# The router's eight columns inside the first shared block's gate product, and the routing at places 23 to 27 of each tile

## The chip, the cores and the metric

The kernel runs on one core of one Trainium2 chip. The metric is the device time of one execution in microseconds; lower is better. Five engines take part: TensorE (PE: matrix products; its weight loads are shown as PEld), VectorE (DVE), ScalarE (ACT), GpSimd (POOL), and SyncE (SP), which issues the DMAs. Each engine works through its own list of instructions in order, and semaphores order them against each other.

## The reference

The input x is 2 x 2048 tokens of 128 values. Four layers follow, each with a residual and a layer norm behind it:

```python
x = layernorm(x + linear_attention(x))          # 16 heads, chunks of 128
x = layernorm(x + int8_matmul(x))               # x quantised by its largest value
x = layernorm(x + lstm(x))                      # gates, c = f*c + i*z over time, norm of c
x = layernorm(x + moe(x))
# moe, with x flattened to tokens:
router = x @ Wg                                 # 8 experts
top_logits, idx = top_k(router, 2)
w = 0, at idx: softmax(top_logits)
h = silu(x @ W1[e]) * (x @ W2[e])               # 8 experts of 176 hidden values
y = sum over e of w[t, e] * (h[e] @ W3[e])
y += (silu(x @ Ws1) * (x @ Ws2)) @ Ws3          # shared part, 352 hidden values
```

## The kernel before, in words

**Stages.** The tokens are cut into 8 tiles of 512. The attention of all tiles runs first (up to about 185 us), since the int8 scale needs the largest value of the whole x. A ramp, written out by hand in `ramp`, brings the first two tiles through the later layers (to about 225 us). Then `moe_tile(t)` runs for t = 0 to 7, the last stage of the program.

**A tile.** All hidden values of the moe are cut into 14 blocks of 128 (11 routed, 3 shared, one of these with 96 rows only). They are worked on as j = 0 to 13, the shared ones first. For each block TensorE makes an "up" pair, gate and u, and a "down" product that adds to y. Every product is made as three fp32r products (high x high, high x low, low x high) in `product3`, so a block has 9 matmuls of 512 columns. ScalarE makes silu of the gate and later `hid_hi`, the rounded hidden values; VectorE multiplies (`gu`, `hid`; a shared block needs only `hid`); GpSimd makes the rest of the rounding, `hid_lo` (L1026). `AHEAD` = 3: in round j of tile t TensorE makes up of block j + 3 and down of block j, so rounds 11 to 13 make the up pairs of blocks 0 to 2 of tile t + 1.

**Places.** Between the blocks every engine runs pieces of the earlier layers for later tiles. `recur(t + 2, ...)` is the int8 layer and the LSTM of tile t + 2, `quantise(t + 3, ...)` the rounding for the int8 layer, and `emit(t + 1, ...)` the end of the LSTM layer and the routing of tile t + 1. Each piece has a place from 0 to 27: in round j every engine calls them with 2j at the round's start and with 2j + 1 at its end, so the numbers fix where on each engine an instruction stands. On TensorE up and down of the round lie between the two; on VectorE the products of block j + 3; on ScalarE silu of block j + 3 and `hid_hi` of block j + 2; on GpSimd `hid_lo` of block j + 2.

**The routing of tile t + 1, before.** TensorE turns x3 (place 15), ScalarE and VectorE make its two roundings `x3T_hi` and `x3T_lo` (16, 17). At 18.5, between up and down of round 9, TensorE makes the router's logits from them, four times two matmuls (L1959, L1961) with 128 tokens as weights and 16 or 8 moving columns. VectorE picks the two largest in three parts, `route(t, 0..2)` at 19, 22 and 23 (L1483 to L1512), with a tanh by ScalarE between (21), and leaves the weights spread to 128 columns in `w_units`. TensorE turns these (25, L1648) and ScalarE copies the result to `w_bc` (26, L709), which the routed blocks of the next tile multiply by, from round 0 on.

**Others around it.** The cell scan of tile t + 2 (VectorE, place 21, L1386) is turned by TensorE at 24; VectorE makes its statistics at 24 (L1294, L1298), GpSimd the norm's factors at 25 (L980 to L988), and ScalarE `c_norm` at place 0 of the next tile, behind the copy `yT` of the finished sums (L737, L601). TensorE's int8 product for a later tile (place 2, L1859) waits for `c_norm`, since it writes the bank that `c_norm` reads:

```python
elif step == 2:
    pe.wait_ge(s["xqT_ready"], t + 1)
    ...
        pe.wait_ge(nm_r[1], SUB * t)
```

## Time and profile before

| | us |
|---|---|
| median of 3 runs | 539.54 |
| lowest, highest | 538.26, 539.56 |
| profiled execution | 539.21 |
| its span, first to last instruction | 537.4 |
| TensorE busy | 489.7 (91%) |
| VectorE busy | 402.4 (75%) |
| ScalarE busy | 325.3 (61%) |
| GpSimd busy | 303.0 (56%) |

Busy time is the sum of an engine's instructions; matmuls overlap in the pipeline, so their durations are longer than the distance of their starts. The shares are means over all stages. In the timeline an "idle before" in brackets is the time in which the engine had nothing to do ahead of that row, with the instruction that released it.

### The profile page before, as it was taken

The page shows a single profiled execution, that of the slowest core. Times are in us where ns is not written, and L with a number is a line of the kernel's source. Part 1 is how long each engine was busy: PE and PEld are TensorE (multiplying, and loading weights), DVE is VectorE, ACT ScalarE, POOL GpSimd, SP SyncE. Part 2 cuts the span into 40 slices and gives each one's busy share as a digit, 9 for nine tenths or more (in the row PEclk, how much of TensorE's full clock was granted, in tenths as well). Part 3 has the DMA queues.
Part 4 walks back from the last instruction along what each step waited for, and adds up shares of the span by engine and source line. Part 5 has one row for each costly group of instructions (what it writes and reads, how often), then busy time and mean ns, then how long its engine had stood idle before and what let it go on. Part 6 is the DMA issues. An engine that isn't in the chain of part 4 may idle for free. (4 is left out here: it accounts for less than half of the span.)

```text
span 537.4 us, 12660 instructions
## 1 busy us (share of the span) xinstructions
PE 489.7 (91%) x4283; PEld 393.2 (73%) x4283; DVE 402.4 (75%) x1110; ACT 325.3 (61%) x718; POOL 303.0 (56%) x411
## 2 busy tenths in 40 slices
PE   5899999999999687889999999999999999999994
PEld 3788888888887565667777777777677777777783
DVE  4386596696686867776787887887887886888685
ACT  3654765755753326458657657757657757656653
POOL 8443463463563214176576576676676676657563
PEclk9999999999999889999999999999999999999998
DMA  5610000000000000000000000000000000000001
GB/s 140 151 43 1 22 23 3 23 22 3 2 3 3 1 1 2 1 1 0 2 0 2 20 1 1 21 1 2 20 2 1 21 0 2 21 1 1 21 0 40
DMA packets 15077, 8.36 MB, mean 16 GB/s; under 512 B 1603, under 2 KB 15014, under 8 KB 15014
## 3 DMA queue, kind: packets, MB, share of 16 engines
q1 hardware_dynamic: 15014, 7.56, 5.2%
q8 instruction: 34, 0.56, 0.4%
q14 instruction: 29, 0.24, 0.2%
HBM read 5.46 MB, written 2.10 MB: 14 GB/s over the span
## 5 line engine op out<-in xcount | busy, mean ns | idle before, releaser
L1026 POOL TENSOR_TENSOR hid_lo<-hid,hid_hi 128x512 fp32r<-128x512 f32 (+1 forms) x111 | 143.6, 1295 | 96.9 <-ACT hid_hi L732 93.4
L1530 DVE TENSOR_TENSOR gu<-bank0to,w_bc 128x512 f32<-128x512 f32 x88 | 60.6, 689 | 31.6 <-PE bank0to L1656 29.8
L1652 PE MATMUL bank0to<-x3T_hi,w_hi 128*128 128x512 f32 (+1 forms) x192 | 78.5, 409 | 0.0
L1656 PE MATMUL bank0to<-x3T_lo,w_hi 128*128 128x512 f32 (+1 forms) x192 | 75.9, 395 | 0.1
L1653 PE MATMUL bank0to<-x3T_hi,w_lo 128*128 128x512 f32 (+1 forms) x192 | 75.7, 394 | 0.0
L732 ACT ACTIVATE hid_hi<-hid 128x512 fp32r<-128x512 f32 (+1 forms) x112 | 69.9, 624 | 7.3 <-DVE hid L1538 6.0
L1135 DVE TENSOR_TENSOR scores<-bank0to,causal_half 128x768 f32<-128x768 f32 x32 | 30.6, 956 | 45.4 <-PE bank0to L1723 45.3
L1534 DVE TENSOR_TENSOR hid<-gu,bank0to 128x512 f32<-128x512 f32 x64 | 44.0, 687 | 20.0 <-ACT bank0to L721 18.3
L721 ACT ACTIVATE bank0to<-bank0to 128x512 f32<-128x512 f32 x64 | 37.6, 587 | 29.5 <-PE bank0to L1656 29.4
L1652 PE MATMUL bank<-hid_hi,w_hi 128*128 128x512 f32 (+1 forms) x112 | 44.8, 400 | 0.0
L1656 PE MATMUL bank<-hid_lo,w_hi 128*128 128x512 f32 (+1 forms) x112 | 44.4, 397 | 0.1
L1653 PE MATMUL bank<-hid_hi,w_lo 128*128 128x512 f32 (+1 forms) x112 | 44.3, 395 | 0.0
L1656 PEld LDWEIGHTS bank0to<-x3T_lo,w_hi 128*128 128x128 f32 (+1 forms) x192 | 35.8, 186 | 9.3 <-DVE x3T_lo L1460 0.5
L529 ACT ACTIVATE v_own<-v_tok 32x128 f32<-32x128 f32 x128 | 40.5, 316 | 3.0
L1652 PEld LDWEIGHTS bank0to<-x3T_hi,w_hi 128*128 128x128 f32 (+1 forms) x192 | 35.9, 187 | 7.4 <-ACT x3T_hi L700 0.2
L1653 PEld LDWEIGHTS bank0to<-x3T_hi,w_lo 128*128 128x128 f32 (+1 forms) x192 | 36.0, 187 | 7.3
L1723 PE MATMUL bank0to<-qT,k_heads 32*128 32x64 f32 (+1 forms) x1024 | 36.2, 277 | 0.0
L1723 PEld LDWEIGHTS bank0to<-qT,k_heads 32*128 32x128 f32 x1024 | 32.6, 190 | 4.4 <-issue 1.3
L985 POOL TENSOR_TENSOR rstd<-var_eps,minus_half 128x4 f32<-128x4 f32 x27 | 29.5, 1094 | 4.0
L1765 PE MATMUL bank<-scores,v_own 128*36 128x64 f32 (+1 forms) x1024 | 30.0, 213 | 0.0
L1765 PEld LDWEIGHTS bank<-scores,v_own 128*36 128x36 f32 x1024 | 26.5, 117 | 4.7 <-issue 0.3
L888 POOL TENSOR_SCALAR k_heads<-kT,in_quad 128x512 f32<-128x512 f32 x30 | 20.6, 702 | 12.8 <-DVE kT L1114 12.8
(257 smaller groups left out, 1167.5 us busy)
## 6 DMA issues: line engine op xcount, KB each, us to landing
x_cur<-in_L_attn_x_dram SPq DMA_DIRECT2D x8, 256.0 KB, 2.8
out_dram<-x SPq DMA_DIRECT2D x7, 256.0 KB, 2.3
w_ff<-in_L_ffn_W_dram SPq DMA_DIRECT2D x2, 704.0 KB, 5.8
w_ff<-in_L_ffn_W_dram SPq DMA_DIRECT2D x8, 88.0 KB, 3.8
w_ff<-in_L_ffn_Ws_dram SPq DMA_DIRECT2D x2, 176.0 KB, 6.6
w_nat<-in_L_attn_W_dram SPq DMA_DIRECT2D x1, 256.0 KB, 3.4
out_dram<-x SPq DMA_DIRECT2D x2, 128.0 KB, 1.8
w_raw<-in_L_ffn_weight_int_dram SPq DMA_DIRECT2D x1, 128.0 KB, 3.6
```

The source lines that it names most:

```text
L529: nc.scalar.activation(v_own[p][32 * r:32 * r + 32, :, QUADS * b:QUADS * (b + 1), r, 0:D], v_tok[p][32 * b:32 * b + 32, :, r::4, 0:D], ACT ...
L721: nc.scalar.activation(ps_g[j % 3][:], ps_g[j % 3][:], ACT.Silu).then_inc(s["silu_ready"], 1)
L732: nc.scalar.activation(hid_hi[b][0:m], hid[b][0:m], ACT.Copy).then_inc(s["hi_ready"], 1)
L1026: nc.gpsimd.tensor_tensor(hid_lo[b][0:m], hid[b][0:m], hid_hi[b][0:m].bitcast(F32), ALU.subtract)\
L1135: nc.vector.tensor_tensor(scores[:], ps_scores, causal_half[:].unsqueeze(1).to_broadcast([P, QUADS, SCORES]), ALU.mult).then_inc(s["masked ...
L1530: nc.vector.tensor_tensor(gu[j % 2][:], ps_u[j % 2][:], w_bc[p][:], ALU.mult)\
L1534: nc.vector.tensor_tensor(hid[b][:], gu[j % 2][:], ps_g[j % 3][:], ALU.mult)\
L1652: nc.tensor.matmul(o, w1, x_hi, start=first, stop=False)
L1653: nc.tensor.matmul(o, w0, x_hi, start=False, stop=False)
L1656: return nc.tensor.matmul(o, w1, x_lo, start=False, stop=last)
L1723: ins = nc.tensor.matmul(ps_scores[:, g, at:at + span], k_heads[p][rows, 4 * n + b, :, :].rearrange("p r j -> p (r j)"), qT[p][rows, end - ...
L1765: ins = nc.tensor.matmul(ps_numT[rows, end - size:end], v_own[p][:, n, QUADS * b + g, :, :].rearrange("p r d -> p (r d)"), scores[:, g, at ...
```

## The change

The router's eight columns are laid into the weights beside the 96 gate columns of the short shared block, and this block becomes block 0 (`block_of`). Its gate product now has 104 output rows, and rows 96 to 103 are the logits of 512 tokens, one expert a row. The eight router matmuls, the split of the router's weights and its own tiles are gone. ScalarE copies these eight rows to `logits_T` ahead of silu of block 0; TensorE turns them in four pieces at place 23; VectorE copies the result where it added two halves before. The three parts of the routing stand at 24, 25 and 26 (before 19, 22, 23), the tanh at 25 (21), the turn of `w_units` at 27 (25) and the copy `w_bc` at 27 (26). The turn of x3 moves from 15 to 16, its roundings from 16 and 17 to 17 and 18. In the ramp the same pieces are placed in the same sequence.

```diff
-    W_COLS = 2 * HALL + NJ * P
+    W_COLS = 2 * HALL + EXPERTS + NJ * P
...
-        w_router = sb("w_router", [P, EXPERTS])
-        w_router_2 = sb("w_router_2", [P, 2, EXPERTS], F32R)
+        logits_T = sb("logits_T", [LASTK + EXPERTS, TILE])
...
-                ("out", 15): 4}
+                ("out", 16): 4}
...
-            out(15, 16, 17)
+            out(16, 17, 18)
             up_first()
-            second(20, 21, 22)
-            out(18.5, 19)
+            second(20)
+            logits_out()
+            second(21, 22)
+            out(23, 24)
             begin(0)
-            out(21, 22, 23)
+            out(25, 26)
             begin(1)
             second(24, 25)
             begin(2)
-            out(25, 26)
+            out(27)
...
-            return REST + P * (b - NJR), REST + HSH + P * (b - NJR)
+            return REST + P * (b - NJR), REST + HSH + EXPERTS + P * (b - NJR)
 
         def block_of(j):
 
-            return NJR + j if j < SHARED else j - SHARED
+            return NJR + (j + SHARED - 1) % SHARED if j < SHARED else j - SHARED
...
-            sp.dma_start(w_router[:], Wrouter).then_inc(s["wl_router"], 16)
+            sp.dma_start(w_ff[:, REST + HSH:REST + HSH + EXPERTS], Wrouter).then_inc(s["wl_ff"], 16)
...
-                elif step == 16:
+                elif step == 17:
                     act.wait_ge(s["x3T_ps"], t + 1)
                     if not (isinstance(t, int) and t < 2):
                         act.wait_ge(s["u_ps"], NJ * (t - 1))
                     nc.scalar.activation(x3T_hi[p][:], ps_b[:], ACT.Copy).then_inc(s["x3hi_ready"], 1)
-                elif step == 21:
+                elif step == 25:
                     act.wait_ge(s["arg_ready"], t + 1)
                     act.wait_ge(s["route_step"], ROUTE * t)
                     nc.scalar.activation(tanh_arg[:], arg[:], ACT.Tanh, scale=0.5).then_inc(s["targ_ready"], 1)
-                elif step == 26:
+                elif step == 27:
                     act.wait_ge(s["wT_ps"], t + 1)
                     if not (isinstance(t, int) and t < 2):
                         act.wait_ge(s["gu_ready"], NJR * (t - 1))
                     nc.scalar.activation(w_bc[p][:], ps_b[:], ACT.Copy).then_inc(s["wT_ready"], 1)
 
+            def logits_out(t):
+                act.wait_ge(s["g_ps"], NJ * t + 1)
+                act.wait_ge(s["logit_ps"], t)
+                nc.scalar.activation(logits_T[LASTK:LASTK + EXPERTS], ps_g[0][LASTK:LASTK + EXPERTS], ACT.Copy)\
+                  .then_inc(s["logitT_ready"], 1)
+
             def block_silu(t, p, j):
 
                 n = NJ * t + j
                 m = units(j)
+                if j == 0 and t:
+                    logits_out(t)
...
-            pool.wait_ge(s["wl_router"], 16)
-            nc.gpsimd.tensor_copy(w_router_2[:, 0, :], w_router[:]).then_inc(s["router_hi"], 1)
-            pool.wait_ge(s["router_hi"], 1)
-            nc.gpsimd.tensor_tensor(w_router_2[:, 1, :], w_router[:], w_router_2[:, 0, :].bitcast(F32), ALU.subtract)\
-              .then_inc(s["router_ready"], 1)
-            pool.wait_ge(s["wl_ff"], 16 * (6 + EXPERTS))
+            pool.wait_ge(s["wl_ff"], 16 * (7 + EXPERTS))
...
-                elif step == 17:
+                elif step == 18:
-                elif step in (19, 22, 23):
-                    route(t, (19, 22, 23).index(step))
+                elif step in (24, 25, 26):
+                    route(t, (24, 25, 26).index(step))
...
-                    step(nc.vector.tensor_reduce(logits[:], ps_b[:, 0:SUB * 2 * EXPERTS]
-                                                 .rearrange("p (s a e) -> p s e a", s=SUB, a=2), AX.X, ALU.add))
+                    step(nc.vector.tensor_copy(logits[:].rearrange("p s e -> p (s e)"), ps_b[:, 0:SUB * EXPERTS]))
...
-                elif step == 15:
+                elif step == 16:
-                elif step == 18.5:
-                    pe.wait_ge(s["x3hi_ready"], t + 1)
-                    pe.wait_ge(s["x3lo_ready"], t + 1)
-                    pe.wait_ge(s["router_ready"], 1)
+                elif step == 23:
+                    pe.wait_ge(s["logitT_ready"], t + 1)
+                    experts = slice(LASTK, LASTK + EXPERTS)
                     for n in range(SUB):
-                        o = 2 * EXPERTS * n
-                        tok = slice(P * n, P * n + P)
-                        nc.tensor.matmul(ps_b[:, o:o + 2 * EXPERTS], x3T_hi[p][:, tok],
-                                         w_router_2[:].rearrange("p a e -> p (a e)"), start=True, stop=False)
-                        ins = nc.tensor.matmul(ps_b[:, o:o + EXPERTS], x3T_lo[p][:, tok], w_router_2[:, 0, :],
-                                               start=False, stop=True)
+                        ins = nc.tensor.transpose(ps_b[:, EXPERTS * n:EXPERTS * (n + 1)],
+                                                  logits_T[experts, P * n:P * n + P], ident[experts, experts])
                     ins.then_inc(s["logit_ps"], 1)
-                elif step == 25:
+                elif step == 27:
                     pe.wait_ge(s["route_step"], ROUTE * (t + 1))
...
-                product3(ps_g[j % 3][0:m], *ff(up_cols(j)[0], m), x3T_hi[p][:], x3T_lo[p][:], True, True,
+                with_logits = m if j else m + EXPERTS
+                product3(ps_g[j % 3][0:with_logits], *ff(up_cols(j)[0], with_logits), x3T_hi[p][:], x3T_lo[p][:], True, True,
                          None if j else ("x3lo_ready", t + 1))\
                     .then_inc(s["g_ps"], 1)
...
-                    if not last:
-                        emit(t + 1, 1 - p, 2 * j + 0.5)
                     down(t, p, j)
```

How the rows move is shown for tile t = 1 and later. On VectorE, before, from the products of block 12 (round 9) to the cell scan (round 10), part 0 of the routing (logits to arg) stands ahead of the cell scan:

```order
L1530 TENSOR_TENSOR gu<-bank0to,w_bc 128x512
L1534 TENSOR_TENSOR hid<-gu,bank0to 128x512
L1483 TENSOR_REDUCE logits<-bank 128x32
L1487 MAX sorted_l<-logits 128x8 x4
L1489 TENSOR_TENSOR two_largest<-sorted_l 128x4
L1490 TENSOR_TENSOR at_least<-logits,sorted_l 128x32
L1491 TENSOR_TENSOR above<-logits,sorted_l 128x32
L1493 SCALAR_TENSOR_TENSOR arg<-logits,two_largest 128x32
L1378 SCALAR_TENSOR_TENSOR iz<-tanh_i,tanh_z 128x512
L1530 TENSOR_TENSOR gu<-bank0to,w_bc 128x512
L1534 TENSOR_TENSOR hid<-gu,bank0to 128x512
L1386 SCALAR_TENSOR_TENSOR cell_0<-f_gate,carry,iz 128x512
```

After, the same stretch goes from the scan over hid of block 0 (96 rows) and the cell's statistics to part 0:

```order
L1394 SCALAR_TENSOR_TENSOR cell_0<-f_gate,carry,iz 128x512
L1403 COPY carry<-cell_0 128x1
L1545 TENSOR_TENSOR hid<-silu_g,bank0to 96x512
L1302 BN_STATS stats<-bank 128x6 x4
L1306 BN_AGGR mv<-stats 128x2 x4
L1491 COPY logits<-bank 128x32
L1494 MAX sorted_l<-logits 128x8 x4
L1496 TENSOR_TENSOR two_largest<-sorted_l 128x4
L1497 TENSOR_TENSOR at_least<-logits,sorted_l 128x32
L1498 TENSOR_TENSOR above<-logits,sorted_l 128x32
L1500 SCALAR_TENSOR_TENSOR arg<-logits,two_largest 128x32
L1545 TENSOR_TENSOR hid<-silu_g,bank0to 128x512
```

Part 0 has moved from ahead of the scan to behind the statistics of the cell, and the statistics from behind w_units to ahead of the routing. On VectorE the end of the routing, before, with hid of block 1 (L1538 in its first row) between its parts:

```order
L1505 TENSOR_TENSOR chosen<-score_e,sorted_s 128x32
L1538 TENSOR_TENSOR hid<-silu_g,bank0to 128x512
L1509 SCALAR_TENSOR_TENSOR w2x<-tanh_arg,chosen 128x32
L1512 TENSOR_SCALAR w_units<-w2x 128x512
L1294 BN_STATS stats<-bank 128x6 x4
L1298 BN_AGGR mv<-stats 128x2 x4
L1538 TENSOR_TENSOR hid<-silu_g,bank0to 128x512
L1538 TENSOR_TENSOR hid<-silu_g,bank0to 96x512
```

After, with hid of block 1 ahead of part 1 and hid of block 2 behind w_units:

```order
L1545 TENSOR_TENSOR hid<-silu_g,bank0to 128x512
L1505 TENSOR_TENSOR in_order<-at_least,rev_index 128x32
L1507 SCALAR_TENSOR_TENSOR score_e<-above,in_order 128x32
L1510 MAX sorted_s<-score_e 128x8 x4
L1512 TENSOR_TENSOR chosen<-score_e,sorted_s 128x32
L1516 SCALAR_TENSOR_TENSOR w2x<-tanh_arg,chosen 128x32
L1519 TENSOR_SCALAR w_units<-w2x 128x512
L1545 TENSOR_TENSOR hid<-silu_g,bank0to 128x512
L1537 TENSOR_TENSOR gu<-bank0to,w_bc 128x512
```

Part 1 and part 2 now follow each other with nothing between, behind hid of block 1. On ScalarE, before, the copy w_bc (the multiplier of the routed blocks) stands ahead of silu of block 2, and yT and c_norm follow behind that:

```order
L719 ACTIVATE silu_g<-bank0to 128x512
L732 ACTIVATE hid_hi<-hid 128x512
L719 ACTIVATE silu_g<-bank0to 128x512
L732 ACTIVATE hid_hi<-hid 128x512
L709 ACTIVATE w_bc<-bank 128x512
L719 ACTIVATE silu_g<-bank 96x512
L732 ACTIVATE hid_hi<-hid 128x512
L737 ACTIVATE yT<-bank 128x512
L601 ACTIVATE c_norm<-bank,shift,rstd 128x128 x4
```

After, from the copy of the logits' rows on:

```order
L718 ACTIVATE logits_T<-bank0to 8x512
L731 ACTIVATE silu_g<-bank0to 96x512
L744 ACTIVATE hid_hi<-hid 128x512
L731 ACTIVATE silu_g<-bank0to 128x512
L744 ACTIVATE hid_hi<-hid 96x512
L708 ACTIVATE tanh_arg<-arg 128x32
L731 ACTIVATE silu_g<-bank 128x512
L744 ACTIVATE hid_hi<-hid 128x512
L713 ACTIVATE w_bc<-bank 128x512
L749 ACTIVATE yT<-bank 128x512
L605 ACTIVATE c_norm<-bank,shift,rstd 128x128 x4
```

The copy w_bc now stands directly ahead of yT and c_norm. On TensorE the turn of w_units stood ahead of the up products of block 2, and stands behind them and behind down of block 13; the turn of logits_T stands directly ahead of the turn of the cell.

## Rows read from the trace of the kernel before

**Rows 1.** Busy time by stretch: us, PE, PEld, DVE, ACT, POOL (instructions), PEclk, DMA

```profile
305.00:355.00 50.00, 48.10 (x230) 36.96 (x231) 39.60 (x104) 35.33 (x71) 35.39 (x42) 1.00 0.02 6
```

**Rows 2.** Timeline of TensorE: start, duration, engine, line, operation, out<-in, [idle before]

```profile
293.69 0.39 PE L1656 MATMUL bank0to<-x3T_lo,w_hi 128*128 128x512 f32 x1
293.92 0.17 PE L1959 MATMUL bank<-w_router,x3T_hi 128*128 128x16 f32 x1
...
295.05 0.39 PE L1653 MATMUL bank<-hid_hi,w_lo 128*128 128x512 f32 x1
```

**Rows 3.** Timeline of TensorE around the turn of c_norm

```profile
312.33 0.40 PE L1656 MATMUL bank<-hid_lo,w_hi 128*128 128x512 f32 x1
...
313.24 0.39 PE L1653 MATMUL bank<-x3T_hi,w_lo 128*128 128x512 f32 x1
```

**Rows 4.** Timeline of TensorE from the turn of w_units to the int8 product

```profile
305.12 0.66 PE L1648 MATMUL bank<-ident,w_units 128*128 128x128 f32 x4 [0.89 <-DVE w_units L1512]
...
307.70 0.39 PE L1652 MATMUL bank0to<-x3T_hi,w_hi 128*128 128x512 f32 x1
...
309.56 0.40 PE L1656 MATMUL bank<-hid_lo,w_hi 128*128 128x512 f32 x1
310.19 0.38 PE L1859 MATMUL bank<-w8T,xqT 128*128 128x128 bf16 x4 [0.23 <-ACT c_norm L601]
```

**Rows 5.** Timeline of TensorE: router and int8 product in the first and third tile

```profile
254.70 0.17 PE L1959 MATMUL bank<-w_router,x3T_hi 128*128 128x16 f32 x1
...
269.57 0.38 PE L1859 MATMUL bank<-w8T,xqT 128*128 128x128 bf16 x4 [0.21 <-ACT c_norm L601]
...
334.54 0.17 PE L1959 MATMUL bank<-w_router,x3T_hi 128*128 128x16 f32 x1
...
350.09 0.38 PE L1859 MATMUL bank<-w8T,xqT 128*128 128x128 bf16 x4 [0.24 <-ACT c_norm L601]
```

**Rows 6.** Timeline of VectorE: part 0 of the routing in the first tile

```profile
256.23 0.22 DVE L1483 TENSOR_REDUCE logits<-bank 128x32 f32<-128x64 f32 x1
...
257.18 0.18 DVE L1493 SCALAR_TENSOR_TENSOR arg<-logits,two_largest 128x32 f32<-128x32 f32 x1
```

**Rows 7.** Timeline of VectorE in the second tile

```profile
301.68 0.18 DVE L1498 TENSOR_TENSOR in_order<-at_least,rev_index 128x32 f32<-128x32 f32 x1
301.89 1.27 DVE L1500 SCALAR_TENSOR_TENSOR score_e<-above,in_order 128x32 f32<-128x32 f32 x1
...
303.81 0.69 DVE L1538 TENSOR_TENSOR hid<-silu_g,bank0to 128x512 f32<-128x512 f32 x1
...
304.63 0.43 DVE L1512 TENSOR_SCALAR w_units<-w2x 128x512 f32<-128x512 f32 x1
304.98 0.88 DVE L1294 BATCH_NORM_STATS2 stats<-bank 128x6 f32<-128x128 f32 x4
...
306.10 0.69 DVE L1538 TENSOR_TENSOR hid<-silu_g,bank0to 128x512 f32<-128x512 f32 x1
```

**Rows 8.** Timeline of GpSimd in the second tile

```profile
301.82 1.30 POOL L1026 TENSOR_TENSOR hid_lo<-hid,hid_hi 128x512 fp32r<-128x512 f32 x1 [1.46 <-ACT hid_hi L732]
305.33 1.29 POOL L1026 TENSOR_TENSOR hid_lo<-hid,hid_hi 128x512 fp32r<-128x512 f32 x1 [2.22 <-ACT hid_hi L732]
...
308.39 1.30 POOL L1026 TENSOR_TENSOR hid_lo<-hid,hid_hi 128x512 fp32r<-128x512 f32 x1
```

**Rows 9.** Timeline of ScalarE in the second tile

```profile
300.55 0.58 ACT L719 ACTIVATE silu_g<-bank0to 128x512 f32<-128x512 f32 x1
...
305.81 0.60 ACT L709 ACTIVATE w_bc<-bank 128x512 f32<-128x512 f32 x1 [0.65 <-PE bank L1648]
...
307.90 0.60 ACT L737 ACTIVATE yT<-bank 128x512 f32<-128x512 f32 x1 [0.29 <-PE bank L1656]
308.54 1.50 ACT L601 ACTIVATE c_norm<-bank,shift,rstd 128x128 f32<-128x128 f32 x4
```

**Rows 10.** Line L1109 on VectorE: duration ns min/median/max, first and last start us

```profile
L1109 DVE TENSOR_SCALAR exp_k<-exp_k x8: 417/1478/1502, 14.3 to 156.4; 128x512 f32<-128x512 f32 x8
```

17 lines of the change are left out of this document (10 added, 7 removed).

## The prediction

> **What bounds the kernel now.** I read the busy table by stretch first: in 305 to 355 us TensorE is busy 48.1 of 50 us at a granted clock of 1.00, while VectorE has 39.6, ScalarE 35.3 and GpSimd 35.4 [rows 1]. So in the seven tiles of the last stage every microsecond that TensorE waits or spends is a microsecond of the program, and the other engines count only where TensorE waits for them. The timeline of TensorE shows what it does: products of 512 columns that start every 0.2325 us (eight intervals from 307.70 to 309.56), broken only by small groups of four turns [rows 4]. Where nobody is late such a group costs little: from the last product before the turn of c_norm to the second product behind it 0.91 us pass, two intervals are 0.465, so the turn costs 0.44 [rows 3], which I split into 0.35 of its own and 0.09 for a slower start of the second product behind it. Two groups in the tile wait. The turn of w_units starts at 305.12 after 0.89 us of idle, and the int8 product at 310.19 after 0.23, released by ScalarE's c_norm [rows 4]. The eight router matmuls cost 295.05 - 293.69 - 0.465 = 0.90 us [rows 2].
>
> Since each tile repeats the order, I measure from one mark to one other: from the place where the router stands (call it B; 293.92 in the tile shown [rows 2]) to the int8 product. Before, that takes 310.19 - 293.92 = 16.27 us in this tile, 350.09 - 334.54 = 15.55 in the next and 269.57 - 254.70 = 14.87 in the first [rows 4, 5]. Outside this stretch no row of TensorE moves (place 15 and place 16 are neighbours there), so what it gains or loses between the marks is what the program does.
>
> **The change, worked out in the tile that starts at 293.92.**
>
> *TensorE up to the turn of the cell.* The router's 0.90 us goes. 27 products stand between B and the new turn of logits_T: 27 x 0.2325 = 6.28, so TensorE is there at 300.20. The eight router columns ride in a product whose 512 moving columns set its time, so they cost nothing. The turn of logits_T has only 8 rows; bounds are 0 and the 0.44 of a 128-row turn [rows 3], and I take the full one, since the rows show the cost of four issues and not of what they move. The Trainium skill ("TensorE: Matmul & The Clock Gate", section "LDWEIGHTS") says that a weight load takes its time from the columns and not from the contraction rows; by that rule too the eight rows save nothing. No run before shows an 8-row load.
>
> The turn waits for ScalarE's copy of the eight rows. That copy stands where silu of block 0 stood, at 300.55, behind work that hangs on TensorE's o gate and so comes 0.90 earlier: 299.65; with 0.60 like its neighbours it ends at 300.25 [rows 9], 0.05 late, nothing. Then the cell turn starts at C = 300.25 + 0.10 + 0.35 = 300.70. The cell scan is no longer behind part 0 of the routing and is done in time.
>
> *TensorE to the turn of w_units.* It now stands one round later, 18 products behind C: 300.70 + 0.35 + 0.09 + 4.19 = 305.33. That is where TensorE would like it.
>
> *VectorE's chain to w_units.* Before, part 0 of the routing ran three rounds ahead of the turn. Now it starts only after the logits turn, and ahead of it stands the cell's statistics (hid of block 0 too, done by then). The cell turn is over 0.66 after C (the duration of four turns, [rows 4]), statistics and aggregation take 306.10 - 304.98 = 1.12 [rows 7]: part 0 starts at 302.48. Its chain to arg takes 257.18 - 256.23 = 0.95 where nothing is in the way [rows 6], a copy of 32 in place of a reduce of 64 saves perhaps 0.03: arg would start at 303.40.
>
> Here is the term that decides. In the trace a VectorE operation that reads two SBUF tensors stands still while GpSimd runs hid_lo: score_e of 128x32, started 0.07 us behind a hid_lo at 301.82, takes 1.27 us and ends with it, where arg takes 0.18 [rows 6 to 8]. When does GpSimd start hid_lo of block 0 now? The gate product of block 1 is done at C + 0.35 + 0.32 + 0.23 + 0.39 = 301.99 (the turn, two starts, and the 0.39 of a product [rows 4]); from silu's start to GpSimd's start is 301.82 - 300.55 = 1.27 [rows 8, 9]; together 303.29. That is 0.1 before arg at 303.40. So arg waits until 303.29 + 1.30 = 304.59. Behind it come hid of block 1 and w2x, together 304.63 - 303.81 = 0.82; part 1, which takes 303.81 - 301.68 = 2.13 with 1.27 - 0.18 = 1.09 of standing still in it, so 1.05 without; and w_units, 0.43 [rows 7]: 304.59 + 0.82 + 1.05 + 0.43 = 306.89. TensorE's turn starts at W = 306.95, after 1.6 us of idle. The wait was meant to go and gets longer: 305.33 against 306.95.
>
> *From the turn to the int8 product.* ScalarE now has w_bc directly ahead of yT and c_norm. Before, w_bc started 0.69 behind the turn, at 305.81, two rounds clear of yT at 307.90. Now they queue: 0.69 + 0.50 (w_bc, whose row has 0.60; its follower on ScalarE starts 0.1 before it ends) + 0.64 (yT to c_norm, 307.90 to 308.54) + 1.50 (c_norm) + 0.15 = 3.5 us behind W [rows 4, 9]. TensorE with 9 products in between is ready 307.70 - 305.12 = 2.58 behind W. So the int8 product waits 0.9 us where it waited 0.4: 306.95 + 3.5 = 310.45.
>
> *Sum.* B to the int8 product takes 16.5 us. Against before: +0.3 in the tile shown, +1.0 in the next, +1.7 in the first. The tiles alternate, so the five that have the product give 1.7 + 0.3 + 1.0 + 0.3 + 1.0 = +4.3. The sixth has none; there only the turn counts, whose successor came 307.70 - 293.92 = 13.8 behind B and now comes 13.4: -0.3. In the last tile ScalarE and GpSimd have half the work; I take 0, with bounds -0.6 (the whole old wait) and +1.0. In the ramp ahead of the tiles the order of VectorE hardly changes, and the routing may start 0.4 earlier: -0.4. Sum +3.6.
>
> *At nothing:* x3T_hi one block later on ScalarE (about 1.2 us, and the lower part is still reached by VectorE at the same time); one more column in each of GpSimd's slices of weights, and two casts less; the router's load into another tile; another order of the three shared blocks. TensorE never waits on any of these in the trace. If the cover of x3T_hi were gone, it would cost its 1.2 us less the three rounds' slack up to block 0's gate product, so nothing still.
>
> The profiled execution took 539.21 us, the median of the runs shown is 539.54. 539.2 + 3.6 = 542.8 in the profile's terms, 543.1 against the runs: slower by 0.7%.
>
> **The rivals.**
>
> *Part 0 slips through.* Arg misses GpSimd's start by 0.1 us only. If it gets in first, hid of block 1 runs inside hid_lo and in_order is the one that stands still, until 304.59; the chain then ends 0.6 earlier, since only hid (0.69 in its row, 0.6 to its follower [rows 7]) is hidden. Seven tiles: -4.3, so 538.8. For it: the margin is the size of my rounding. Against it: x norms, scan and hid of block 0 can only make VectorE later.
>
> *A second stop.* From one hid_lo start to the next with the norm's four small operations between them GpSimd takes 308.39 - 305.33 = 3.06 us [rows 8], so hid_lo of block 1 starts at 303.29 + 3.06 = 306.35. W_units would start at 306.47. It has one SBUF input, but such an operation is stopped as well: TENSOR_SCALAR of 128x512 takes 0.42 or 1.48 [rows 10]. Then w_units ends near 308.05, and 1.15 us is lost in six tiles: +6.9, so 549.7 and 550 against the runs. This is the case of the Trainium skill's rule ("SBUF — State Buffer", section "SBUF: two separate sides"): VectorE with two SBUF inputs or in a 2-port mode and GpSimd hold the shared pair as an exclusive lock, for the whole instruction, and whoever starts first wins. The trace agrees with it for score_e (1.27 against 0.18); for w_units no coincidence is in the trace. What speaks against the case is that its margin too is 0.1.
>
> *The wait goes after all (the other side).* If VectorE is through with w_units before 305.33, the turn costs 0.44 and no more. W falls by 1.6 us in seven tiles, -11.3: 531.5, faster by 1.5%. Place: the turn behind down of block 13; price: the chain above from the cell turn's end, 5.6 us, against TensorE's 4.0; it decides at 1.6 us less. Even with no stop it is 4.3 us, so it needs an error of mine in the order, or statistics that start before the logits turn. The int8 product would still wait for c_norm.
>
> **How the numbers follow.** One stop per tile: 0.35, own range 541 to 545.5. Slipping through: 0.22. Second stop: 0.25. The wait goes: 0.08. The rest, 0.10, is tiles that mix these. A measurement of this kernel can tell about 0.3% (1.6 us) from no change. Faster than 537.9: the 0.08, 0.05 of slipping through and 0.05 of the rest, 0.18. Within: 0.17, nearly all of it slipping through. Slower: 0.65. The range 536 to 551 leaves out the case without a wait and what lies beyond a second stop.
>
> **What would show it.** TensorE's idle before the turn of w_units near 1.6 us in each tile (1.0: slipping through; 2.8: second stop; none: the last rival), released by w_units; idle before the int8 product about 0.7 to 0.9 in place of 0.23; none before the cell turn; logits turn with little or no idle; w_bc, yT and c_norm back to back on ScalarE; one of at_least, above, arg at about 1.2 us. The prediction is wrong if the stretch from block 12's up products to the int8 product is not longer than before in the odd tiles.

## The result, and the profile after

| | before | after |
|---|---|---|
| median of 4 runs, us | 539.52 | 560.21 |
| lowest, highest | 538.26, 539.56 | 558.18, 564.01 |
| profiled execution, span | 539.21, 537.4 | 560.74, 558.8 |
| TensorE busy | 489.7 (91%) | 493.1 (88%) |
| TensorE's idle before the w_units turn | 4.1 | 22.2 |
| mean granted clock | 0.990 | 0.962 |

The change makes the kernel slower by 3.9% (ratio 1.0394, 95% interval 1.0369 to 1.042). The forecast was 543.1 us with a range of 536 to 551: the sign is right, the size is not. The excess is 20.7 us, not 3.6.

The waits of the changed kernel name the place at once (engine, line and tile waited for, us in total, times, longest):

```profile
PEld bank L1655 <- DVE w_units L1519: 25.6, 8, 4.2
ACT w_bc L713 <- PE bank L1655: 23.6, 7, 4.3
PE bank L1655 <- DVE w_units L1519: 22.2, 8, 3.8
```

TensorE's timeline shows what such a wait looks like (start, duration, engine, line, operation, tiles, [idle before]); the same stretch before is in [rows 4]:

```profile
301.23 0.40 PE L1663 MATMUL bank<-hid_lo,w_hi 128*128 128x512 f32 x1
301.70 0.41 PE L1963 MATMUL bank<-ident,logits_T 8*128 8x8 f32 x4
302.04 0.66 PE L1655 MATMUL bank<-ident,cell 128*128 128x128 f32 x4
...
306.49 0.40 PE L1663 MATMUL bank<-hid_lo,w_hi 128*128 128x512 f32 x1
310.66 0.67 PE L1655 MATMUL bank<-ident,w_units 128*128 128x128 f32 x4 [3.77 <-DVE w_units L1519]
311.07 0.69 PE L1659 MATMUL bank0to<-x3T_hi,w_hi 128*128 128x512 f32 x1
311.56 0.63 PE L1660 MATMUL bank0to<-x3T_hi,w_lo 128*128 128x512 f32 x1
311.99 0.63 PE L1663 MATMUL bank0to<-x3T_lo,w_hi 128*128 128x512 f32 x1
...
314.55 0.43 PE L1663 MATMUL bank<-hid_lo,w_hi 96*128 96x512 f32 x1
314.81 0.40 PE L1866 MATMUL bank<-w8T,xqT 128*128 128x128 bf16 x4
```

Two things are new here. The turn of w_units waits 3.77 us where 0.89 stood in [rows 4] and 1.6 was forecast. Behind it the products start every 0.425 us in place of 0.2325, and last 0.63 in place of 0.39. The windows show the clock in this stretch (us, then busy time of PE, PEld, DVE, ACT and POOL, PEclk, DMA):

```profile
308.00:311.00 3.00, 0.34 (x3) 0.34 (x4) 2.96 (x3) 0.00 (x0) 2.33 (x2) 1.00 0.00 0
311.00:312.00 1.00, 1.00 (x6) 0.81 (x5) 0.20 (x1) 0.64 (x2) 0.00 (x0) 0.59 0.00 0
312.00:313.00 1.00, 1.00 (x4) 0.81 (x3) 0.00 (x0) 1.00 (x3) 0.00 (x0) 0.50 0.00 0
...
314.00:315.00 1.00, 1.00 (x7) 0.55 (x7) 0.97 (x2) 0.88 (x2) 0.00 (x0) 0.71 0.00 0
315.00:316.00 1.00, 1.00 (x8) 0.85 (x6) 0.34 (x1) 0.00 (x0) 0.95 (x1) 1.00 0.00 0
```

The granted clock goes from 1.00 (2.4 GHz) to 0.50 (1.2 GHz) right behind the idle stretch and is back at 1.00 some 4 us later. In the kernel before, each window of 50 us from 200 to 500 us has 1.00.

Now VectorE's chain to w_units, and GpSimd beside it:

```profile
297.57 1.49 DVE L1386 SCALAR_TENSOR_TENSOR iz<-tanh_i,tanh_z 128x512 f32<-128x512 f32 x1 [0.76 <-ACT tanh_z L653]
...
302.40 0.68 DVE L1545 TENSOR_TENSOR hid<-silu_g,bank0to 96x512 f32<-96x512 f32 x1 [0.24 <-ACT silu_g L731]
303.00 0.88 DVE L1302 BATCH_NORM_STATS2 stats<-bank 128x6 f32<-128x128 f32 x4
303.80 0.36 DVE L1306 BATCH_NORM_AGGREGATE mv<-stats 128x2 f32<-128x6 f32 x4
304.09 0.15 DVE L1491 COPY logits<-bank 128x32 f32<-128x32 f32 x1
...
304.76 1.30 DVE L1497 TENSOR_TENSOR at_least<-logits,sorted_l 128x32 f32<-128x32 f32 x1
...
306.19 0.68 DVE L1545 TENSOR_TENSOR hid<-silu_g,bank0to 128x512 f32<-128x512 f32 x1
...
307.93 1.23 DVE L1516 SCALAR_TENSOR_TENSOR w2x<-tanh_arg,chosen 128x32 f32<-128x32 f32 x1
309.19 1.42 DVE L1519 TENSOR_SCALAR w_units<-w2x 128x512 f32<-128x512 f32 x1
```

```profile
297.21 1.30 POOL L1034 TENSOR_TENSOR hid_lo<-hid,hid_hi 128x512 fp32r<-128x512 f32 x1
...
304.72 1.29 POOL L1034 TENSOR_TENSOR hid_lo<-hid,hid_hi 96x512 fp32r<-96x512 f32 x1 [0.48 <-ACT hid_hi L744]
...
307.84 1.26 POOL L1034 TENSOR_TENSOR hid_lo<-hid,hid_hi 128x512 fp32r<-128x512 f32 x1
309.06 1.26 POOL L954 TENSOR_TENSOR x_b<-x_all,rows_bc 128x512 f32<-128x512 f32 x1
```

Lay the two side by side. A "stop" below is a VectorE operation that stands still while a GpSimd operation runs. At_least (128x32) starts 0.04 us behind hid_lo of block 0 and takes 1.30 where its like (above, at 305.98) takes 0.18; w2x starts 0.09 behind hid_lo of block 1 and takes 1.23; w_units starts 0.13 behind x_b and takes 1.42 where [rows 7] have 0.43. Each ends within 0.3 us of the GpSimd operation that it met. There are three stops in the chain, where the forecast had one and the rival two. They stand in each of the four tiles with a wait of 3.77 us. Hid of block 0 and the statistics, which read a bank, run beside a hid_lo (302.95 to 304.23) in their plain time. A fourth stop lies ahead of the chain: iz takes 1.49 beside the hid_lo of 297.21, where it took 0.68 before. Experiment 8 shows that it costs nothing.

### The profile page after: what moved, and what is told of

The parts are those of the page before. It is cut to its first block, busy times and chain, and to the rows that moved or that the text cites. A ratio compares the mean times of both kernels' runs of the same rounds, so it can differ in the third digit from the quotient of the medians.

```text
span 558.8 us, 12602 instructions
## 1 busy us (share of the span) xinstructions
PE 493.1 (88%) x4251; PEld 395.0 (71%) x4251; DVE 406.7 (73%) x1110; ACT 328.8 (59%) x726; POOL 304.3 (54%) x409
## 4 chain that ended last, share of the span: by engine, by line
PE 52%; DVE 18%; issue 12%; ACT 8%; POOL 6%; DVEq 0%; POOLq 0%; DMA 0%; SPq 0%; ACTq 0%
PE bank L1655 7%; PE bank0to L1659 5%; PE bank0to L1730 5%; PE bank0to L1663 5%; PE bank0to L1660 5%; PE bank L1663 5%; PE bank L1659 5%; PE bank L1660 4%; PE bank L1747 4%; ACT x L605 4%; PE bank L1772 3%; POOL hid_lo L1034 2%; POOL rstd L993 2%; DVE w2x L1516 2%; PE bank L1695 1%
## 5 line engine op out<-in xcount | busy, mean ns | idle before, releaser
L1659 PE MATMUL bank0to<-x3T_hi,w_hi 128*128 128x512 f32 (+1 forms) x192 | 81.8, 426 | 0.0
L1663 PE MATMUL bank0to<-x3T_lo,w_hi 128*128 128x512 f32 (+1 forms) x192 | 78.0, 406 | 0.1
L1660 PE MATMUL bank0to<-x3T_hi,w_lo 128*128 128x512 f32 (+1 forms) x192 | 78.0, 406 | 0.0
L1663 PEld LDWEIGHTS bank0to<-x3T_lo,w_hi 128*128 128x128 f32 (+1 forms) x192 | 37.2, 194 | 9.9 <-DVE x3T_lo L1468 0.5
L1660 PEld LDWEIGHTS bank0to<-x3T_hi,w_lo 128*128 128x128 f32 (+1 forms) x192 | 37.3, 194 | 7.2
L1659 PEld LDWEIGHTS bank0to<-x3T_hi,w_hi 128*128 128x128 f32 (+1 forms) x192 | 37.1, 193 | 7.3 <-ACT x3T_hi L704 0.2
L909 POOL TENSOR_SCALAR a_var<-a_mv 128x4 f32<-128x4 f32 x7 | 1.4, 198 | 47.2 <-DVE a_mv L1197 47.2
```

Source lines behind the costliest of these rows:

```text
L1659: nc.tensor.matmul(o, w1, x_hi, start=first, stop=False)
L1660: nc.tensor.matmul(o, w0, x_hi, start=False, stop=False)
L1663: return nc.tensor.matmul(o, w1, x_lo, start=False, stop=last)
```

## The experiments

The "steady tiles" are the third to the sixth. Their distance, from one w_units turn to the next, is 43.95 us in the changed kernel and 40.26 in the kernel before (mean of an odd and an even tile). All ratios are against the kernel before on the same chip.

**1. Is it the routing chain at all? The chain left out.**

```diff
-                    step(nc.vector.tensor_copy(logits[:].rearrange("p s e -> p (s e)"), ps_b[:, 0:SUB * EXPERTS]))
-                    after(1)
+                    nc.vector.tensor_copy(logits[:].rearrange("p s e -> p (s e)"), ps_b[:, 0:SUB * EXPERTS])\
+                      .then_inc(s["route_step"], ROUTE - 1)
...
-                                                 w2x[:].rearrange("p s e -> p (s e)").unsqueeze(2)
+                                                 logits[:].rearrange("p s e -> p (s e)").unsqueeze(2)
```

> The changed kernel with the routing left out on VectorE: after the copy of the logits w_units is made from them directly, at the same place (place 26); the eight-wide MAXes, the comparisons, the scores, w2x and ScalarE's tanh are gone, so the output is not the reference's. Everything else of the change stays (router's columns in the gate product, logits copy on ScalarE, logits turn at place 23, w_units turn at place 27, the x3 turn one place later). Theory (the whole excess is VectorE's routing chain between the logits turn and the w_units turn, with what it draws after it): TensorE's idle before the w_units turn goes from 3.77 us to below 0.5 in the steady tiles, the granted clock stays 1.00 behind it, and the time is 531 to 534 us. Rival A (the new places of turns and roundings, or the added ScalarE copy and gate product, cost by themselves): the time stays above 540 us with the idle gone. Rival B (the lock alone, not the chain): no different from theory here, told apart by the run with small hid_lo.

Measured: 528.44 us (528.23 to 528.75), ratio 0.9809 (0.9794 to 0.9824). No idle before the turn, steady tile 39.12 us. More than the excess, 31.8 us, hangs on this chain. The rest of the change does not hold the time above 540 us, so rival A falls. What the rest is worth by itself can't be read here, since the kernel before has its routing and this one has none; experiment 9 has that comparison.

**2. The chain whole, its stops taken away.** Hid_lo of blocks 0 and 1 is computed for 8 of its 512 columns only, from the second tile on.

```diff
-                if step == 0 and t > 1:
+                if step == 0 and t == 2:
                     add_bias(t)
...
-                if step == 9 and t > 2:
+                if step == 13 and t > 2:
+                    add_bias(t)
+                elif step == 9 and t > 2:
...
-                nc.gpsimd.tensor_tensor(hid_lo[b][0:m], hid[b][0:m], hid_hi[b][0:m].bitcast(F32), ALU.subtract)\
-                  .then_inc(s["lo_ready"], 1)
+                cols = slice(0, 8) if t and j < 2 else slice(0, TILE)
+                nc.gpsimd.tensor_tensor(hid_lo[b][0:m, cols], hid[b][0:m, cols], hid_hi[b][0:m, cols].bitcast(F32),
+                                        ALU.subtract).then_inc(s["lo_ready"], 1)
```

> The changed kernel with GpSimd's three long operations taken from beside the routing: add_bias (x_b) is issued at place 13 of the tile before in place of place 0 behind hid_lo of block 1, and hid_lo of blocks 0 and 1 subtracts 8 of its 512 columns in tiles 1 to 7 (the rest keeps old values, so the output is not the reference's). The routing is whole and at its places. Theory (three stops of VectorE, about 1.1 us each): at_least, w2x and w_units take 0.2, 0.2 and 0.43 us in place of 1.30, 1.23 and 1.42; w_units ends at about 307.4 on the old scale and TensorE waits about 0.7 us before its turn in place of 3.77; no fall of the clock; the int8 product waits again (about 0.9 us). Time 560 - 6 x 3.1 - 8 + 5 = about 541 us (538 to 544). Rival (the chain is long by itself, the stops only lie beside other waits): idle before the turn stays above 2 us and the time above 550 us.

Measured: 537.9 us (536.34 to 539.79), ratio 0.9982 (0.9968 to 0.9996), steady tile 40.10 us. VectorE's rows in this kernel, and TensorE's:

```profile
302.09 0.20 DVE L1500 TENSOR_TENSOR at_least<-logits,sorted_l 128x32 f32<-128x32 f32 x1
...
304.26 0.19 DVE L1519 SCALAR_TENSOR_TENSOR w2x<-tanh_arg,chosen 128x32 f32<-128x32 f32 x1
304.49 0.43 DVE L1522 TENSOR_SCALAR w_units<-w2x 128x512 f32<-128x512 f32 x1
```

```profile
304.97 0.66 PE L1658 MATMUL bank<-ident,w_units 128*128 128x128 f32 x4 [0.75 <-DVE w_units L1522]
308.29 0.38 PE L1869 MATMUL bank<-w8T,xqT 128*128 128x128 bf16 x4 [0.52 <-ACT c_norm L605]
```

The idle is the 0.7 that was expected (0.75), and the time is 3 us below the expected 541, just outside its range. With the three stops gone the change costs nothing, so 22 us are these stops and what follows from them. (Iz still stands still here, for 1.47 to 1.49 us.)

**3. One stop taken away: only add_bias moved** (the first two hunks of experiment 2).

> The changed kernel with add_bias alone moved on GpSimd, from place 0 (behind hid_lo of block 1, beside VectorE's w_units) to place 13 of the tile before; the computation is whole. Theory (three separate stops): w_units takes 0.43 us in place of 1.42, the idle before its turn falls from 3.77 to about 2.8 us in four tiles, the fall of the clock stays (it came behind 2.44 and 2.68 us too): 560 - 4 = about 556 us (554 to 558). If the clock no longer falls behind 2.8 us: 549 to 551 us. Rival (the third stop hides behind another, or VectorE only meets the next GpSimd operation): no change, 559 to 561 us.

Measured: 555.14 us (551.46 to 557.89), ratio 1.03 (1.0243 to 1.0357). The idle is 2.78 us in five tiles, 0.99 less in four, as expected for a stop of its own, and the time is within 554 to 558. In the profiled execution the clock fell behind each of these waits; in the tile shown it was down already when the turn began, which therefore takes 1.12 us in place of 0.66.

```profile
309.11 1.12 PE L1657 MATMUL bank<-ident,w_units 128*128 128x128 f32 x4 [2.79 <-DVE w_units L1521]
```

**4. The three stops avoided by order alone: part 0 of the routing ahead of the cell statistics on VectorE.**

```diff
                 for j in range(NJ):
+                    if not last and j == 12:
+                        emit(t + 1, 1 - p, 2 * j)
                     if t + 2 < NT:
                         recur(t + 2, p, k, 2 * j)
...
-                    if not last:
+                    if not last and j != 12:
                         emit(t + 1, 1 - p, 2 * j)
```

> The changed kernel with one swap on VectorE: at place 24 the routing's part 0 is issued ahead of the cell statistics in place of behind them (1.1 us earlier); all else stays. Theory (the stops are chance meetings, decided by who starts first): at_least, above and arg start at about 303.7 on the old scale, ahead of hid_lo of block 0 (304.72), so the first stop goes or falls on in_order with 0.3 us; part 2 ends at about 307.7, ahead of hid_lo of block 1 (307.84) and of add_bias, so that all three stops go; idle before the turn about 1.0 us, the clock stays at 1.00, the int8 product waits 0.5 to 0.9 us again: 541 to 545 us. Rival (later statistics hold rstd, shift and c_norm, and the stops only meet other operations of the chain): 550 us or more.

Measured: 543.35 us (540.76 to 544.62), ratio 1.0075 (1.005 to 1.01). From a chain that begins 1.1 us earlier, 17 us come back. The rows of VectorE and of GpSimd show all three meetings missed. In their place two_largest, a short one, takes 0.64 in place of 0.17, so it stands still for 0.47 us, behind hid_lo of block 13 (300.44 to 301.73):

```profile
301.11 0.64 DVE L1496 TENSOR_TENSOR two_largest<-sorted_l 128x4 f32<-128x4 f32 x1
301.67 0.18 DVE L1497 TENSOR_TENSOR at_least<-logits,sorted_l 128x32 f32<-128x32 f32 x1
...
305.08 0.43 DVE L1519 TENSOR_SCALAR w_units<-w2x 128x512 f32<-128x512 f32 x1
305.42 0.68 DVE L1545 TENSOR_TENSOR hid<-silu_g,bank0to 128x512 f32<-128x512 f32 x1
```

```profile
302.19 1.30 POOL L1034 TENSOR_TENSOR hid_lo<-hid,hid_hi 96x512 fp32r<-96x512 f32 x1 [0.47 <-ACT hid_hi L744]
...
305.51 1.28 POOL L1034 TENSOR_TENSOR hid_lo<-hid,hid_hi 128x512 fp32r<-128x512 f32 x1
```

W_units gets in 0.43 us ahead of hid_lo of block 1; hid of block 2, with one operand in a bank, runs beside it for its plain 0.68 us. Idle before the turn: 1.18 to 1.20 in five tiles. In the last tile arg (1.29) and w2x (1.08) are still stopped, and the idle is 2.46.

**5. The place alone, in the kernel before** (its own router, its own x3 places; only the routing's places are those of the change).

```diff
-                elif step in (19, 22, 23):
-                    route(t, (19, 22, 23).index(step))
+                elif step in (24, 25, 26):
+                    route(t, (24, 25, 26).index(step))
...
-                elif step == 25:
+                elif step == 27:
                     pe.wait_ge(s["route_step"], ROUTE * (t + 1))
```

> The kernel before with one part of the change alone: the routing's parts on VectorE at places 24, 25 and 26 in place of 19, 22 and 23, ScalarE's tanh of arg at 25 and its w_bc at 27, the w_units turn at 27 in place of 25. The router stays 8 products of its own at place 18.5, the x3 turn stays at 15, no column is added to a gate product. Theory (the place of the routing is the whole loss: cell statistics, two shared blocks' hid and three GpSimd stops lie between its start and the w_units turn): TensorE waits 3 to 4 us before the turn in the steady tiles and the clock falls behind it; time 558 to 564 us. Rival (what costs is the detour of the logits through ScalarE, the turn and the later logits): the routing has its logits five places earlier here, so the wait stays near 1 us and the time at 540 to 545 us.

Measured: 556.62 us (555.65 to 559.29), ratio 1.0324 (1.0292 to 1.0356). So the place alone, with the old way to the logits, makes 17 of the 21 us; that is 1.4 us below the expected range. The idle is 2.57 to 2.66 us in five tiles and not the 3 to 4 that were expected, since there are two stops here. VectorE and GpSimd in this kernel:

```profile
304.50 1.28 DVE L1492 TENSOR_TENSOR above<-logits,sorted_l 128x32 f32<-128x32 f32 x1
...
307.55 0.19 DVE L1510 SCALAR_TENSOR_TENSOR w2x<-tanh_arg,chosen 128x32 f32<-128x32 f32 x1
307.78 1.37 DVE L1513 TENSOR_SCALAR w_units<-w2x 128x512 f32<-128x512 f32 x1
```

```profile
307.57 1.30 POOL L1027 TENSOR_TENSOR hid_lo<-hid,hid_hi 128x512 fp32r<-128x512 f32 x1
308.83 1.45 POOL L947 TENSOR_TENSOR x_b<-x_all,rows_bc 128x512 f32<-128x512 f32 x1
```

Here w2x starts 0.02 us ahead of hid_lo of block 1 and gets by, and it is w_units that stands behind it: this is the rival "a second stop" as the prediction drew it. W_units then runs before x_b, whose row is 1.45 here and 1.26 in the changed kernel. In the changed kernel it was the short w2x that waited, and by the time w_units came x_b had begun.

**6. What the clock costs: the wait filled with products for nothing.**

```diff
+                    if t > 1:
+                        pe.wait_ge(s["route_step"], ROUTE * t + 1)
+                        for _ in range(14 if t < 6 else 8):
+                            nc.tensor.matmul(ps_b[:], w_hi[:, 0:P], x3T_hi[p][:], start=True, stop=True)
                     pe.wait_ge(s["route_step"], ROUTE * (t + 1))
```

> The changed kernel with products for nothing put on TensorE in the wait before the w_units turn (14 products of 512 columns, 3.3 us, in tiles 2 to 5, 8 products in tiles 6 and 7; they write the bank that the turn then overwrites). The routing and all else stay, so w_units comes at the same time. Theory 1 (the clock's fall is what it looks like: eight products at 0.425 in place of 0.2325 us, 1.6 us a tile, all on the path): the granted clock is 1.00 behind the turn and the time falls by 1.6 x 5 = 8 us, to about 552. Theory 2 (the slow products only cover the int8 product's wait for c_norm, which comes back with 0.9 us): it falls by 0.7 x 5 = 3 to 4 us, to about 556. Rival (the fall of the clock isn't tied to the idle time): clock and time stay, 560 us.

Measured: 554.5 us (552.91 to 556.67), ratio 1.0282 (1.0255 to 1.031). The granted clock is 1.00 in each window of 50 us from 250 to 500 us, so with TensorE at work in the wait no fall comes behind it. A steady tile takes 43.15 us in place of 43.95: 0.80 us a tile and 5.7 in all, near theory 2. The slow stretch does cover the wait for c_norm, which is back on the int8 product:

```profile
314.72 0.38 PE L1866 MATMUL bank<-w8T,xqT 128*128 128x128 bf16 x4 [0.51 <-ACT c_norm L605]
```

**7. More room for the chain: the turn later.** The w_units turn stands behind the up products of block 3, and w_bc behind c_norm.

```diff
+                    if j == 0:
+                        weights_turned_out(t, p)
...
+                    if j == 0:
+                        turn_weights(t)
                     down(t, p, j)
```

> The changed kernel with the w_units turn moved from place 27 to behind the up products of block 3 in the next round (round 0 of its own tile), and ScalarE's w_bc behind the four c_norm norms of that round; VectorE and GpSimd unchanged, computation whole. The chain on VectorE keeps its length, so w_units still ends at the same time, but 6 products (1.4 us) now stand between the old place and the new. Theory: the wait falls from 3.77 to about 2.4 us in four tiles, from 2.8 and 2.4 to 1.4 and 1.0 in the last two, to 0 in the first; 560 - 8 = about 551 us if the clock still falls behind 2.4 us, 543 to 545 if it doesn't. Rival (w_bc is needed at once by VectorE's gu of block 3, so that the wait only moves to hid of block 3 and the up products of block 5): 556 to 560 us.

Measured: 543.64 us (539.98 to 546.1), ratio 1.0068 (1.0036 to 1.0101). The idle is 2.40 us in four tiles, then 1.40 and 1.09, as worked out; the time is the one expected where the clock does not fall. The ten runs lie in two groups, around 540.3 (four) and around 545.3 (five), with one between; in the profiled one, of 545.8, the clock fell behind the waits at 391 and 434 us and not behind the equal ones at 309 and 350. This is not the whole of the gap between the groups: three of the five slower runs have a mean clock of 0.981 and the four faster ones 0.984, which is too little for 5 us. What else parts them stays open.

```profile
309.00:317.00 8.00, 7.72 (x42) 6.28 (x43) 6.69 (x13) 4.82 (x9) 3.83 (x3) 1.00 0.00 0
...
391.00:399.00 8.00, 7.68 (x34) 6.00 (x35) 5.37 (x9) 4.55 (x8) 2.56 (x2) 0.79 0.00 0
434.00:442.00 8.00, 7.96 (x36) 6.40 (x37) 5.20 (x8) 4.55 (x8) 2.82 (x3) 0.79 0.01 2
```

**8. The x3 turn and its roundings put back** to places 15, 16 and 17, all else as changed.

> The changed kernel with the x3 turn and its two roundings back at places 15, 16 and 17 (from 16, 17 and 18), all else as changed. Theory (this part of the change lies beside other work): no difference from the changed kernel, 558 to 562 us, with the same 3.8 us waits before the w_units turn. Rival (the later roundings hold the first gate product, and through it the logits): 2 us or more below the changed kernel.

Measured: 560.22 us (555.47 to 562.25), ratio 1.038 (1.0342 to 1.0418): no difference. The waits before the turn are the same 3.77. Iz runs in its plain 0.69 us here, so its stop in the changed kernel costs nothing. One of the four equal waits was followed by no fall of the clock, and the tile behind it took 43.10 us, against 43.95 in the changed kernel: the price of the fall once more, 0.85 us.

**9. What is gained where nothing stops?** Three kernels with experiment 7's turn, experiment 4's swap and experiment 3's move of add_bias, and one with the turn alone. The fast variant is the changed kernel with all three:

> The changed kernel with three moves together: the w_units turn behind the up products of block 3 and w_bc behind c_norm, part 0 of the routing ahead of the cell statistics, and add_bias at place 13 of the tile before. Theory: w_units ends at about 307.7 on the old scale, the turn's new slot is at about 308.1, so TensorE doesn't wait for it; w_bc no longer stands ahead of c_norm, so the int8 product waits less; a steady tile takes about 39.1 us as without the routing chain. Time 526 to 530 us, below the kernel before. Rival (w_bc behind c_norm comes too late for gu of block 3, or later statistics delay c_norm): 532 to 538 us.

Measured: 532.55 us (531.82 to 533.02), ratio 0.9869 (0.985 to 0.9889). It is 1.3% faster than the kernel before; of the kernels here that do the whole computation only its twin below is as fast. In the steady tiles the turn has no idle before it, the int8 product waits 0.39, and a tile takes 38.97 us:

```profile
305.25 0.43 DVE L1523 TENSOR_SCALAR w_units<-w2x 128x512 f32<-128x512 f32 x1
```

```profile
305.55 0.40 PE L1669 MATMUL bank0to<-x3T_lo,w_hi 128*128 128x512 f32 x1
305.79 0.61 PE L1661 MATMUL bank<-ident,w_units 128*128 128x128 f32 x4
...
307.48 0.38 PE L1872 MATMUL bank<-w8T,xqT 128*128 128x128 bf16 x4 [0.39 <-ACT c_norm L604]
...
497.08 0.66 PE L1661 MATMUL bank<-ident,w_units 128*128 128x128 f32 x4 [1.07 <-DVE w_units L1523]
```

It misses its expectation by 2.5 us and falls into the range of the rival, but not for the rival's reasons: the steady tiles are as fast as the theory said, and TensorE's waits in them are no longer than in experiment 1. The loss lies at the two ends. The last turn waits 1.07 us. And from the first turn to the second it takes 42.10 us, where experiment 1 has 39.53: the first int8 product waits 2.71 us for c_norm (1.52 in experiment 1), and behind that wait the granted clock is 0.50 from 231 to 233 us, where experiment 1 has 1.00.

The same with the x3 places put back:

> The fast variant of the changed kernel (turn behind block 3's up products, w_bc behind c_norm, part 0 ahead of the statistics, add_bias at place 13) with the x3 turn and its roundings back at places 15, 16 and 17. Theory: the same as the fast variant, 531.5 to 533.5 us. Rival (the places matter once nothing else waits): 2 us or more to either side.

Measured: 531.94 us (531.22 to 532.9), ratio 0.9869 (0.9852 to 0.9887): no difference here either. Its steady tile takes 38.96 us.

The same order in the kernel before, with its own router:

> The kernel before, with its own router (8 products at place 18.5), its own x3 places, and the same order as the fast variant: routing at places 24 to 26 with part 0 ahead of the cell statistics, tanh at 25, w_units turn behind the up products of block 3, w_bc behind c_norm, add_bias at place 13. What is missing against the fast variant is the router's columns in the gate product and the x3 places. Theory (the columns save the router's 0.90 us and add a logits turn of 0.44, as the prediction summed): 532.5 + 8 x 0.46 = about 536 us. Rival (the detour through ScalarE and the turn cost what the columns save): within 1 us of the fast variant.

Measured: 535.28 us (534.98 to 535.85), ratio 0.9931 (0.9916 to 0.9946). The one to compare with is the kernel just above, on the same chip and with the same x3 places: 531.94 us. So the router's columns in the gate product are worth 3.3 us, near the 3.7 of the sum.

And the later turn alone in the kernel before:

> The kernel before with the w_units turn alone moved behind the up products of block 3 and w_bc behind c_norm; routing stays at places 19, 22 and 23 and the router at 18.5. Theory (before waits 0.89, 0.84, 0.83 and 0.40 us at the w_units turn, and a little for c_norm, and each wait is on the path): 3 to 4 us below before, 535 to 537 us. Rival (w_bc comes later than gu of block 3 wants it, which takes the gain back): 538 to 540 us.

Measured: 538.39 us (537.56 to 539.92), ratio 0.9987 (0.9973 to 1.0001): the range of the rival, by another way. The wait before the turn is gone in every tile, and VectorE's gu does wait for w_bc (3.29 us in the tile of 310), but what TensorE loses again stands elsewhere: 0.33 us before the up products of block 2, released by hid, and 0.79 before the int8 product for c_norm, where it waited 0.23 [rows 4]. That is the 0.89 that the turn had; in the next tile the int8 product waits 0.57.

## Why the prediction was wrong

*Bound by TensorE, and place of the loss: right.* The wait before the w_units turn is where the time went, and the chain on VectorE is why.

*TensorE's own costs: nearly right.* From the last product ahead of it to the cell turn the new group takes 302.04 - 301.23 - 0.23 = 0.58: 0.34 for the turn (0.44 was taken) and 0.24 for ScalarE's copy, which comes later than the 0.05 forecast. Not in the sum was a gain: before, the cell turn itself waited 0.25 to 0.27 us for the scan (a gap of 0.42), and that is gone. The reason that the prediction gave, part 0 no longer ahead of the scan, is not it: in experiment 5 part 0 is moved too, and the cell turn still waits 0.25. What covers the wait is then the 0.58 of the new group ahead of the turn, which no run took apart. The slot of the w_units turn, forecast at C + 4.63, is at 306.49 + 0.23 = 306.72, C + 4.68.

*Part 0's start: too early by 0.27.* "Hid of block 0 too, done by then" is the step. Hid of block 0 waits for its silu, which now stands behind the copy of the logits on ScalarE, runs from 302.40 and holds the statistics until 303.00. Part 0 starts at C + 2.05, not C + 1.78.

*The first stop: right,* on at_least in place of arg. Hid_lo of block 0 starts at C + 2.68 (forecast C + 2.59; the terms given, 301.99 + 1.27, make 303.26 and not 303.29).

*The rest of the chain after the first stop: the step that failed.* The prediction let it run free to 306.89 (C + 6.19) and gave the second stop 0.25, as a rival. Its own numbers spoke for that rival: they put w_units 0.12 us behind the start of hid_lo of block 1 (306.47 against 306.35), just as they put arg 0.11 behind hid_lo of block 0, and only arg was taken as stopped. By them hid_lo of block 1 would start at C + 5.65; it starts at C + 5.80, and it is w2x, at C + 5.89, that meets it. The margin of 0.1 us was called too small to decide, but both sides of it hang on the same event, the end of hid_lo of block 0: behind it (306.01) VectorE has 1.92 us of work up to w2x, and GpSimd 1.83 of small operations up to hid_lo of block 1; in experiment 5 it is 1.81 and 1.83. Once the first stop has lined the two up, w2x or w_units meets the second, tile after tile. This stop adds 1.04 us to w2x (1.23 in place of 0.19) in the five tiles behind the first. Experiment 4, where the first is missed, misses the second. So does the first tile of the changed kernel, the one case of the rival "part 0 slips through": there in_order is stopped, for 0.49 us and behind hid of block 1, w_units is done at 267.48, hid_lo of block 1 starts at 267.80, and the idle is 0.90.

*The third stop was in no case.* Behind hid_lo of block 1 GpSimd's next instruction is add_bias, with the same size and two SBUF inputs, and it is issued in the round of the turn. The rivals looked at one operation of GpSimd and not at its queue. It costs 0.99 us in four tiles (experiment 3); the last two tiles have no add_bias, and wait 2.78 and 2.44 us.

*The clock was in no case.* The granted clock was taken as 1.00 throughout, since no stretch of the tiles before showed less. From the w_units turn to the int8 product 314.81 - 310.66 = 4.15 us pass in the changed kernel and 3.32 in experiment 2: 0.83 us of cost, though the slow products lose 3.74 - 9 x 0.2325 = 1.65, because the wait for c_norm is covered. Experiments 6 and 8 give 0.80 and 0.85.

*The int8 product's wait: forecast 0.7 to 0.9 of idle,* measured 0.52 where the clock stays up, and none where it falls. W_bc, yT and c_norm do run back to back, as said.

The steady tile adds up: idle before the turn +3.34 (3.77 against 0.43 on average), slow clock +0.83, int8 wait +0.29, logits turn for router 0.58 - 0.90 = -0.32, cell turn's wait -0.42: +3.72. Measured: 43.95 - 40.26 = +3.69. The forecast had +0.65. The first tile is apart: from int8 product to int8 product it takes 40.95 us (229.90 to 270.85) and 38.83 before, +2.12 where +1.7 was forecast, and a fall of the clock is in it that the prediction did not have.

The sign and the place of the loss were forecast by the mechanism that was found. The size was not.

The Trainium skill's rule of the exclusive lock ("SBUF — State Buffer", section "SBUF: two separate sides") was the one that spoke for the dearer rival, and it had the better of it: all three stops have the length that it gives, and w_units, for which the trace before had no coincidence, takes 1.42 and 1.37 us beside GpSimd and 0.43 alone.

## What to carry to other kernels

When a moved chain on one engine meets one operation of another engine that stops it, list that other engine's whole queue over the chain's length, and lay both out again from the end of the first stop: a stop aligns the two, and the next ones are no longer independent chances. Price a wait of TensorE that reaches some microseconds with the clock behind it too, and as a spread of the runs. And when a chain sits beside such stops, 1 us of order can be worth more than the whole edit: here the swap of two pieces on VectorE gave 17 us, the router's columns about 3.

## What the runs showed of the hardware

*The clock falls behind waits of a few us, but not every time.* In the changed kernel the idle of 3.77 us is equal in four tiles; the mean granted clock of a stretch of 8 us from the turn on is 0.79, 0.79, 0.79 and 0.64. In the kernel of experiment 8 one of the four equal waits is followed by no fall:

```profile
308.00:316.00 8.00, 6.72 (x35) 5.24 (x36) 4.67 (x7) 5.54 (x12) 3.02 (x3) 1.00 0.00 0
351.00:359.00 8.00, 7.13 (x32) 5.84 (x33) 4.13 (x7) 4.86 (x11) 2.60 (x3) 0.79 0.00 0
```

Falls came behind 2.44, 2.68 and 2.79 us too, and none behind the waits of 0.90, 1.09 and 1.40 us that were read. The first int8 product shows both outcomes for nearly one wait: a fall behind 2.68 us in the changed kernel and 2.71 in experiment 9, none behind 2.64 in the kernel before, 2.67 in experiment 8 and 2.70 in the last kernel of experiment 9. So equal waits come with a fall and without one, and the kernel before has a wait of this size as well. Part of the spread between runs of one kernel goes with this: the four of the changed kernel, 558.18, 559.68, 560.74 and 564.01 us, have mean clocks of 0.965, 0.968, 0.962 and 0.956, the slowest the lowest, though not in strict order. At the lower level a product of 512 columns starts every 0.425 us; the Trainium skill ("TensorE: Matmul & The Clock Gate", section "Wait — 56ns, not 53.3ns?") gives 426.7 ns for it at 1.2 GHz, and the rows agree.

*Which VectorE operations are stopped.* Beside a GpSimd operation with two SBUF inputs of 512 columns, stopped were: tensor_tensor and scalar_tensor_tensor with two SBUF inputs even at 128x32 (1.22 to 1.30 us in place of 0.18), and tensor_scalar of 128x512 with one SBUF input (1.37, 1.42 in place of 0.43). Not stopped: hid (one operand in a bank; 0.68 throughout). GpSimd stands still for VectorE too: x_b takes 1.45 us beside w_units in experiment 5 and 1.26 in the changed kernel. Who goes next is not the same in both: in the changed kernel, where the short w2x had stood still, x_b got in ahead of w_units, and in experiment 5, where w_units itself stood still, w_units ran ahead of x_b. This is the order of the starts, and was not tested by itself.
